# The query norm moved from the rotated queries into the exponential of a local-attention kernel

## What was changed

The inverse norm of q isn't multiplied into q any more. The exponential takes it as its scale per partition (a query is a partition of the scores), and a new VectorE stage, "neg", multiplies the 8 negated maxima of a tile by it. "roped" and the copy of the inverse norms to PSUM handle k alone. The transposes of q wait for the rotary sum of q in place of "roped". Both exponentials wait for "neg", and so for both maxima. The inverse norms have four slots in place of two, since they are read until the exponential. The planner's wait graph follows, and all its bonuses are other ones, so every engine's order differs.

```diff
-        add("inv", s, m, "POOL", 3290, [("sums", s, m), of("inv_out", two)], age)
-        add("inv_out", s, m, "ACT", 110, [("inv", s, m), of("roped", two)], age, ["inv"])
-        add("roped", s, m, "DVE", 1160, [("inv_out", s, m), ("add_q", s, m), ("add_k", s, m)], age)
-        add("tq", s, m, "PE", 440, [("roped", s, m), of("scores", two)], age, ["tq"])
+        add("inv", s, m, "POOL", 3290, [("sums", s, m), of("exp1", four)], age)
+        add("inv_out", s, m, "ACT", 105, [("inv", s, m), of("roped", two)], age, ["inv"])
+        add("roped", s, m, "DVE", 620, [("inv_out", s, m), ("add_k", s, m)], age)
+        add("tq", s, m, "PE", 440, [("add_q", s, m), of("scores", two)], age, ["tq"])
...
-        add("exp0", s, m, "ACT", 1390, [("max0", s, m), of("inv_sum", two)], age, table="exp")
-        add("exp1", s, m, "ACT", 1390, [("max1", s, m), ("exp0", s, m)], age, table="exp")
+        add("neg", s, m, "DVE", 130, [("max0", s, m), ("max1", s, m), ("inv", s, m)], age)
+        add("exp0", s, m, "ACT", 1390, [("neg", s, m), of("inv_sum", two)], age, table="exp")
+        add("exp1", s, m, "ACT", 1390, [("exp0", s, m)], age, table="exp")
...
-BIAS = {"add_k": -3.25, "add_q": 1.5, "attend": -2.5, "down": 5.25, "exp0": 1, "exp1": 0.25, "ffT": 0.5,
+BIAS = {"add_k": -5.5, "add_q": 1, "attend": 3, "down": 4.25, "exp0": 1.25, "exp1": 0.75, "ffT": 2.5, "ff_add": -4,
...
-                    pe.wait_ge(roped_ready, k + 1)
+                    pe.wait_ge(added_q if stage == "tq" else roped_ready, k + 1)
...
-                    filled(act.activation(b[:, 0:2 * HEADS], inv_norm[:, k % RING, :], ACT.Copy), "inv", s, m)
+                    filled(act.activation(b[:, 0:HEADS], inv_norm[:, k % NORM_RING, HEADS:2 * HEADS], ACT.Copy), "inv", s, m)
...
-                    act.wait_ge((max0_ready, max1_ready)[h], k + 1)
+                    act.wait_ge(maxima_ready, k + 1)
...
-                                             bias=neg_max[:, k % RING, i:i + 1], scale=1.0,
-                                             accum_out=row_sum[:, k % RING, i:i + 1])
+                                             bias=neg_max[:, k % RING, i:i + 1],
+                                             scale=inv_norm[:, k % NORM_RING, 2 * c + h:2 * c + h + 1], accum_out=row_sum[:, k % RING, i:i + 1])
...
-                    dve.wait_ge(added_q, k + 1)
                     dve.wait_ge(added_k, k + 1)
-                    inv = wait_full(dve, "inv", s, m)[:, 0:2 * HEADS].unsqueeze(2).to_broadcast([P, 2 * HEADS, HEAD_D])
-                    rows = rope_a[:, k % RING, :].rearrange("p (h d) -> p h d", d=HEAD_D)
+                    inv = wait_full(dve, "inv", s, m)[:, 0:HEADS].unsqueeze(2).to_broadcast([P, HEADS, HEAD_D])
+                    rows = rope_a[:, k % RING, INNER:2 * INNER].rearrange("p (h d) -> p h d", d=HEAD_D)
                     dve.tensor_tensor(rows, rows, inv, ALU.mult).then_inc(roped_ready, 1)
...
+                if stage == "neg":
+                    dve.wait_ge(max0_ready, k + 1)
+                    dve.wait_ge(max1_ready, k + 1)
+                    dve.wait_ge(inv_norm_ready, k + 1)
+                    neg = neg_max[:, k % RING, :].rearrange("p (h c) -> p h c", h=2)
+                    inv = inv_norm[:, k % NORM_RING, 0:HEADS].rearrange("p (c h) -> p h c", h=2)
+                    dve.tensor_tensor(neg, neg, inv, ALU.mult).then_inc(maxima_ready, 1)
```

More of the change, by code:

```diff
@@ L31 @@
 RING = 2
+NORM_RING = 4
 K_SLOTS = 3
@@ L173, in local_tile @@
         two, lane2, lane3 = local_before(s, m, 2), m - 2, m - 3
-        one = local_before(s, m, 1)
+        one, four = local_before(s, m, 1), local_before(s, m, NORM_RING)
         def of(stage, tile):
@@ L356 @@
 TURN_TABLE = 4
-BIAS = {"add_k": -3.25, "add_q": 1.5, "attend": -2.5, "down": 5.25, "exp0": 1, "exp1": 0.25, "ffT": 0.5,
[L358 to L367, removed]
+BIAS = {"add_k": -5.5, "add_q": 1, "attend": 3, "down": 4.25, "exp0": 1.25, "exp1": 0.75, "ffT": 2.5, "ff_add": -4,
+        "ff_norm": -1.75, "ff_shift": 4, "ff_stats": 3.25, "g_T": 2.25, "g_add": 5.75, "g_exp": 1.75, "g_k": 5.5,
+        "g_k_out": -4.5, "g_max": 0.5, "g_mix": 2.5, "g_nT": 1.75, "g_norm": 0.5, "g_pT": 1.75, "g_q_out": 4.75,
+        "g_scores": -1.75, "g_stats": -2.25, "g_tp": 2.5, "g_v": 4.75, "g_v_out": -2.75, "gelu0": -0.5,
+        "gelu1": -0.5, "gelu2": -2, "hi": -1.5, "hid0": 5.25, "hid1": 2.75, "hid2": -3.25, "i_norm": -1.25,
+        "i_rstd": 3.5, "i_stats": 2, "inv": 3.5, "inv_out": -1.5, "inv_sum": -3.75, "k": -0.75, "kT": 3.5, "lo": 5.5,
+        "load_x": 3, "load_y": -0.25, "max0": 2.25, "max1": 2.5, "mix": 3.75, "nT": 3, "nT_lo": -0.75, "neg": -5.5,
+        "oT": 2, "pT0": 0.5, "pT1": -1, "pass_out": 6, "q": -1, "qT": -0.75, "rope_k": 0.5, "roped": 0.25,
+        "scale": -2, "scores": -2.5, "sq_k": -1.75, "sq_q": -1, "store": -5.25, "sums": -0.25, "tk": -0.25,
+        "tp0": -3, "tp1": -0.75, "tq": -5, "up0": 1, "up1": 1, "up2": -4, "v": 5.75, "v_out": -0.25,
+        "v_shift": -0.25, "wo": 5, "xT": -0.25}
@@ L452, in build @@
         norm2 = sb("norm2", [P, RING, 2 * HEADS])
-        inv_norm = sb("inv_norm", [P, RING, 2 * HEADS])
+        inv_norm = sb("inv_norm", [P, NORM_RING, 2 * HEADS])
         rope_a = sb("rope_a", [P, RING, 2 * INNER])
@@ L517, in build @@
         max1_ready = sem("max1_ready")
+        maxima_ready = sem("maxima_ready")
         exp0_ready = sem("exp0_ready")
@@ L1141, in _ @@
                     pool.wait_ge(summed, k + 1)
-                    if k >= RING:
-                        pool.wait_ge(roped_ready, k - RING + 1)
+                    if k >= NORM_RING:
+                        pool.wait_ge(exp1_ready, k - NORM_RING + 1)
                     pool.tensor_scalar(norm2[:, k % RING, :], norm2[:, k % RING, :], NORM2_MIN, None, ALU.max).then_inc(clipped, 1)
                     pool.wait_ge(clipped, k + 1)
-                    pool.tensor_tensor(inv_norm[:, k % RING, :], norm2[:, k % RING, :], minus_half[:, :],
+                    pool.tensor_tensor(inv_norm[:, k % NORM_RING, :], norm2[:, k % RING, :], minus_half[:, :],
                                        ALU.pow).then_inc(inv_norm_ready, 1)
```

## What the kernel has to compute

```python
q = l2norm(q) * qs
k = l2norm(k) * ksc
q, k = rotary_xpos(q, k)
bq = q.reshape(b, h, w, WINDOW, d) * QK_SCALE
sim = jnp.einsum('bhwid,bhwjd->bhwij', bq, bk)      # bk: own window and the one before
sim = jnp.where(mask, -jnp.finfo(sim.dtype).max, sim)
attn = jax.nn.softmax(sim, axis=-1)
out = jnp.einsum('bhwij,bhwjd->bhwid', attn, bv)
```

## Baseline

| | before |
|---|---|
| time, median of two runs | 1501.71 us (1494.35 to 1509.07) |
| profiled execution | 1496.0 us, span 1494.2 us |
| TensorE, matmul busy | 1349.7 us (90% of the span) |
| VectorE busy | 1210.6 us (81%) |
| ScalarE busy | 1206.9 us (81%) |
| GpSimd busy | 1042.5 us (70%) |
| mean granted TensorE clock | 0.989 |

### One profiled run, no edit

One profiled execution on the slowest core, in us unless ns is written; L12 is line 12 of the kernel. 1 busy time (PEld: TensorE's weight loads), 2 busy tenths in 40 slices (PEclk: granted clock), 3 DMA queues, 4 the chain that ended last, 5 costly groups with the idle time before them and its releaser, 6 DMA issues.

```text
span 1494.2 us, 40464 instructions
## 1 busy us (share of the span) xinstructions
PE 1349.7 (90%) x15240; PEld 1107.6 (74%) x15240; DVE 1210.6 (81%) x2466; ACT 1206.9 (81%) x3704; POOL 1042.5 (70%) x764
## 2 busy tenths in 40 slices
PE   2788898999999989999999999999999999998884
PEld 2577686887787777787777777788878777886763
DVE  5776778879979798989888888788988798887572
ACT  2689797877787689899989889888797779997872
POOL 1887569847757478788787879675776578877470
PEclk9999999999999999999999999999999999999998
DMA  5011101011011101212111211110111111211010
GB/s 191 22 30 30 40 23 44 13 30 29 13 44 23 29 21 32 58 37 58 23 23 40 62 37 45 30 36 13 30 26 30 30 23 30 47 31 37 23 37 21
DMA packets 68591, 53.75 MB, mean 36 GB/s; under 512 B 39216, under 2 KB 51888, under 8 KB 68400
## 3 DMA queue, kind: packets, MB, share of 16 engines
q1 hardware_dynamic: 67536, 50.05, 13.9%
q10 hardware_dynamic: 864, 1.12, 0.2%
HBM read 9.20 MB, written 2.10 MB: 8 GB/s over the span
## 4 chain that ended last, share of the span: by engine, by line
PE 43%; ACT 24%; DVE 15%; POOL 9%; issue 6%; DMA 2%; SPq 1%; POOLq 0%; DVEq 0%; ACTq 0%
ACT probs L882 9%; PE bank L740 4%; PE bank L699 4%; PE bank L728 4%; PE bank L718 4%; PE bank L775 4%; POOL inv_norm L1146 4%; PE bank L749 3%; PE bank L691 3%; DVE rope_a L1032 3%; POOL rope_a L1138 2%; PE bank L693 2%; PE bank L692 2%; POOL probs L1152 2%; ACT L882 2%
## 5 line engine op out<-in xcount | busy, mean ns | idle before, releaser
L1138 POOL TENSOR_TENSOR rope_a<-rope_a,rope_b 128x512 f32<-128x512 f32 x256 | 325.6, 1280 | 123.2 <-DVE rope_b L1020 123.1
L1146 POOL TENSOR_TENSOR inv_norm<-norm,minus_half 128x16 f32<-128x16 f32 x128 | 375.1, 2930 | 10.6
L882 ACT ACTIVATE probs<-bank,neg_max 128x128 f32<-128x128 f32 x1024 | 366.6, 395 | 17.8 <-DVE neg_max L1038 16.7
L1152 POOL TENSOR_TENSOR probs<-probs,inv_sum 128x1024 f32<-128x1024 f32 x128 | 243.6, 1903 | 161.4 <-DVE inv_sum L1044 161.1
L882 ACT ACTIVATION_READ_ACCUMULATOR probs<-bank,neg_max 128x1 f32 x1024 | 240.4, 235 | 0.0
L1038 DVE TENSOR_REDUCE neg_max<-bank 128x4 f32<-128x512 f32 x256 | 169.4, 680 | 44.9 <-PE bank L718 44.4
L1018 DVE TENSOR_TENSOR rope_a<-bank,cos_t 128x512 f32<-128x512 f32 x256 | 174.0, 680 | 34.8 <-ACT squares L852 34.1
L889 ACT ACTIVATE pT<-bank 128x512 f32<-128x512 f32 x256 | 158.4, 624 | 33.5 <-PE bank L728 32.8
L691 PE MATMUL bank<-wqkv_lo,hT_hi 128*128 128x512 f32 x384 | 181.7, 473 | 3.6 <-DVE hT_lo L1007 1.7
L699 PE MATMUL bank<-ident,rope_a 128*128 128x128 f32 x1024 | 145.3, 279 | 32.4 <-DVE rope_a L1032 30.8
L1020 DVE TENSOR_TENSOR rope_b<-bank,sin_t 128x512 f32<-128x512 f32 x256 | 174.1, 680 | 0.0
(11 more groups left out here) (121 smaller groups left out, 2870.6 us busy)
## 6 DMA issues: line engine op xcount, KB each, us to landing
v_even<-v_odd SPq DMA_DIRECT2D x240, 128.0 KB, 2.3
shifted<-y SPq DMA_DIRECT2D x32, 128.0 KB
shifted<-y SPq DMA_DIRECT2D x32, 112.0 KB
y<-in_x SPq DMA_DIRECT2D x8, 256.0 KB, 5.5
x<-in_x SPq DMA_DIRECT2D x8, 256.0 KB, 5.1
out_x<-x SPq DMA_DIRECT2D x8, 256.0 KB, 2.4
probs<-in_wqkv SPq DMA_DIRECT2D x1, 768.0 KB, 6.5
pT<-in_wqkv SPq DMA_DIRECT2D x1, 768.0 KB, 7.6
```

The costliest lines, as they stand in the source:

```text
L882: ins = act.activation(probs[:, shared_slot("local", s, m), i, :], b[:, c * P:(c + 1) * P], ACT.Exp, bias=neg_max[:, k % RING, i:i + 1], s ...
L1138: pool.tensor_tensor(rope_a[:, k % RING, cols], rope_a[:, k % RING, cols], rope_b[:, cols], ALU.add).then_inc((added_q, added_k)[j], 1)
L1146: pool.tensor_tensor(inv_norm[:, k % RING, :], norm2[:, k % RING, :], minus_half[:, :], ALU.pow).then_inc(inv_norm_ready, 1)
L1152: pool.tensor_tensor(probs[:, slot, :, :], probs[:, slot, :, :], inv, ALU.mult).then_inc(probs_ready, 1)
```

## On the chip

Run time went up by 6.0%.

The kernel after takes 1589.6 us, the median of two runs (1587.76 to 1591.43), against 1501.71 us before: the ratio is 1.0601, with a 95% interval of 1.0555 to 1.0646. It is 88 us slower, outside the forecast range and on the other side of it.

What follows compares the result with a forecast made beforehand. Chains passing between engines, with TensorE nearest to full, were taken to set the end. Gains of 15 us and 15 us, less 5 us, made 25 us less, 1477 us; the prediction was 1476 us, range 1448 to 1503 us.

Steps and rivals of the forecast that it cites:

- the strongest way to the other side: Scale per partition makes each of ScalarE's 1024 exponentials some 40 ns longer, 41 us: 1515 us; slower by over 2%: 0.06.
- No engine is full: In two long stretches TensorE is busy 92% and 97%, VectorE 82% and 89%, ScalarE 81% and 82%; cross-engine chains set the end.
- The new product of the maxima: On VectorE, the product of 8 maxima costs 0.15 to 0.2 us, 22 us in all, leaving VectorE some 45 us less.
- its wait: First exponential waits for both maxima and the small product, about 0.9 us more, score bank held as long; costs 5 us.
- The product with the norms: On VectorE, 128x1024 at 1209 ns becomes 128x512 at about 680 ns: 0.53 us in each of 128 tiles, 68 us.
- The halved product and the earlier transposes of q: Earlier transposes of q halve TensorE's 30.8 us wait, gaining 15 us; lighter VectorE gives another 15 us through TensorE's other waits.
- The new orders can move the time either way by a per cent: All engines' orders differ, which can move the time either way by a per cent; the range was wide for that.

## Afterwards

### Why the prediction was wrong

The forecast was 1476 us (1448 to 1503 us), a gain of 25 us; the kernel took 1589.6 us, 88 us more than the 1501.7 us of before. The step that failed is the exponential's scale, which the sum put at nothing; it is the main cause of the loss. It was a constant and is now read per partition, and that lengthens each of the 1024 exponentials: the pitch from start to start in a row of them went from 0.34 to 0.435 us. With a constant scale put back alone, in the same orders, the kernel took 1522.4 us, 67 us less; with a tile of ones as the scale alone in the kernel before, that one took 1570.9 us, 70 us more. Both directions agree. In the second, TensorE's idle time that work on ScalarE ended rose from 33 to 75 us, mostly since ScalarE's copies behind the exponentials came later; TensorE was also busy 32 us longer for the same matmuls, at a granted clock of 0.972 against 0.989. How the two hang together isn't separated.

The whole loss can be split by kernels between before and after, of which each takes up one more group of parts:

| step | time | difference |
|---|---|---|
| before | 1501.7 us | |
| only k multiplied by its norm, orders of before | x 0.9903 (0.9869 to 0.9938) | -14.5 us |
| the same parts in the new orders and banks | 1506.8 us | about +20 us |
| with the small product and the wait for both maxima | 1522.4 us | about +15 us |
| with the scale read per partition: the whole change | 1589.6 us | +67 us |

The steps of the prediction, one by one:

- *A scale per partition makes each exponential perhaps 40 ns longer, 41 us on ScalarE, and the kernel 1515 us.* This stood only as the strongest way to the other side, with a chance of 0.06 for slower, and nothing of it was in the sum of the forecast. This is the step that failed. As a rival it had the direction right, but the size was less than half of what was measured (95 ns, 97 us of ScalarE's work), and no row of the profile before gave the 40 ns or showed that the operand was free. All exponentials of that profile have a constant scale, so it could not tell, and 1024 instructions multiply any such doubt. The Trainium skill ("ScalarE: Activation LUTs", section "What ACT_TABLE_LOAD costs") states that each pointer operand of one value per partition adds about 93 ns to an activation. By that rule an estimate is 1024 x 93 ns = 95 us of ScalarE's work. The trace agrees with it, at 95 ns in the pitch and 82 ns in the mean duration (395 to 477 ns).

- *No engine is full, and TensorE, busy 92 and 97% of two long stretches, is nearest to it, with ScalarE at 81 and 82%.* So the sum looked at what TensorE and VectorE gain, and added work on ScalarE had no place in it. But the 85 to 91 us of busy time that the operand added to ScalarE came back as 67 to 70 us of time, over three quarters. The exponentials stand in a chain: the reciprocals of the row sums, the scaling on GpSimd and the next transposes wait behind them, and so do ScalarE's other copies. In the new orders, from the constant scale to the one per partition, VectorE's wait for the exponentials went from 28.1 to 81.5 us, and GpSimd's for the reciprocals from 183.7 to 218.5 us. In the orders of before, TensorE's waits for the copies of the transposed exponentials and of their product with v went from 13.2 to 26.4 and from 11.8 to 24.1 us. An engine at 81% whose work every tile passes through isn't an engine with spare time.

- *The new product of the maxima costs 0.15 to 0.2 us, 22 us in all, and its wait 5 us of time.* The duration was mis-sized: the median is 0.167 us but the mean 0.386 us, 49 us in all. The long ones are held up by GpSimd. Of the 128 products 40 start while GpSimd is idle, and none of these lasts over 0.17 us. 37 last over 0.25 us: each starts under a GpSimd product of two large tiles, the rotary sum or the scaling of the exponentials, and ends within 0.03 us of it. In the timeline of the kernel after, one starts under a running GpSimd product and ends with it, 585.27 + 1.62 = 586.89 against 584.97 + 1.90 = 586.87:

```profile
585.27 1.62 DVE L1048 TENSOR_TENSOR neg_max<-neg_max,inv_norm 128x8 f32<-128x8 f32 x1
```

```profile
584.97 1.90 POOL L1161 TENSOR_TENSOR probs<-probs,inv_sum 128x1024 f32<-128x1024 f32 x1
```

  The product has both operands in SBUF. The Trainium skill ("SBUF — State Buffer", section "SBUF: two separate sides") states that a VectorE operation with two SBUF inputs and a GpSimd operation that reads SBUF lock each other out of a shared port pair for a whole instruction. The 37 long ones agree with that. The power on GpSimd doesn't: 34 of the small products start under it, though it reads two tiles of 16 elements per partition and lasts 2.9 us on average, and none of them takes over 0.21 us. So here not every GpSimd operation that reads SBUF held the product, only those on large tiles did. VectorE's net saving was 13 us of busy time, where 45 us were expected, and the product with its waits cost about 15 us of time, where 5 us were.

- *The product with the norms falls from 1209 to about 680 ns when it takes k alone.* It fell to 678 ns. This part was right.

- *The halved product and the earlier transposes of q give 30 us.* Alone, in the orders of before, they gave 14.5 us. TensorE's wait at the transposes fell by 20.6 us there, a little more than the 15 us expected. But 61 us less on VectorE and that wait together gave 14.5 us of time, as other waits grew: VectorE's for scores (from 44.4 to 50.9 us) and for exponentials (from 29.2 to 42.1 us), and TensorE's for the scaled exponentials (from 10.3 to 15.1 us). The mechanism was right and the term half as large. In the whole change, with its new orders, even the waits at the transposes hardly fell. ScalarE's for q went from 55.1 to 17.2 us, but its wait for k, which needs the product as before, from 3.9 to 33.4 us, and TensorE idled 30.8 us there in all, as before. The 30.8 us of before were a row for the transposes of q and k together, while the prediction took half of them off for q coming earlier.

- *The new orders can move the time either way by a per cent.* They cost 1.4%, about 20 us: with the same parts, 1506.8 us in the new orders against 1484.7 us in the old, on two chips. TensorE idles 25.6 us at the transposes of q and k there, against 10.2 us in the old orders, and is busy 9.7 us longer (1359.6 against 1349.9 us). Why the new orders do this wasn't traced further. The plans could have warned: played with its own costs, the planner ends at 1445 us before and at 1449 us after, so that it promised no gain either.

### What to carry to other kernels

Before a factor is folded into an activation's scale, price the operand per partition: it cost 0.095 us here each time that it replaced a constant, and with 1024 short activations of 128 elements per partition it outweighed the 68 us of VectorE's time that the halved product saved. When a rival in a forecast rests on an instruction form that no row of the profile shows, its cost belongs in the sum and in the chances, as large as the count makes it. And where a planner with assumed costs lays out the engines' orders, expect that new orders alone can move the time by more than a per cent (1.4% here from the new graph and bonuses together), so judge the work and the order apart.

### What the runs showed of the hardware that was not expected

- The scale read per partition costs a 128x128 activation about 0.095 us whatever it holds: from start to start it takes 0.435 us with the inverse norms and with a tile of ones, and 0.342 us with a constant (mean durations 477, 481 and 389 to 395 ns).
- A VectorE product of only 8 elements per partition lasted from 0.138 to 1.789 us. The 37 of 128 that took over 0.25 us each started under a large GpSimd product and ended within 0.03 us of its end, while none of the 34 that started under GpSimd's power of 16 elements per partition was held.
- A change of one assumed cost in the planner, with the chip's work the same, took the kernel from 1589.6 to 1672.7 us. The mean granted TensorE clock was 0.952 there, with TensorE busy 85% of the span, 0.970 in the kernel after (87%), and 0.989 in the kernel before (90%).
